# Normalised tiles and scattered rows on ScalarE, folded statistics on VectorE, in a fused two-FFN front

### Which function is being tuned?

```python
x = x + 0.5 * _L0_ffn_ref(_layernorm(x), ...)    # layer 0
x = x + _L0_attn_ref(_layernorm(x), ...)         # layer 1, linear attention
x = x + 0.5 * _L0_ffn_ref(_layernorm(x), ...)    # layer 2, the same weights
x = x + 0.5 * _L1_ffn_ref(_layernorm(x), ...)    # layer 3, 8 experts, top 2
x = x + _L1_attn_ref(_layernorm(x), ...)
x = x + 0.5 * _L1_ffn_ref(_layernorm(x), ...)

def _layernorm(x, axis=-1, eps=1e-05):
    m = jnp.mean(x, axis=axis, keepdims=True)
    v = jnp.var(x, axis=axis, keepdims=True)
    return (x - m) / jnp.sqrt(v + eps)
```

### Which lines change?

ScalarE writes `xn`, `l_xn` and the rows, as scale times x plus shift. VectorE adds `bn_aggr` behind `bn_stats`, which gives mean and variance; GpSimd's `stat` is left with 8 operations, the last of which makes the shift. The rows and `l_xn` of a pass are written later in the list, the routing of the chunk of pass 14 moves by some places, and the preparation of the weights `k1` on ScalarE comes after the first `xn`. GpSimd keeps the tags of the rows (with a semaphore of their own), the scatters and the bias.

```diff
-STATS_OPS = 13
+STATS_OPS = 8
...
-        late = {14: ((1, 2), (1, 3), (1, 4)), 15: ((1, 5), (1, 5), (1, 5)), 13: ((2, 0), (2, 1), (2, 2))}
+        late = {14: ((1, 3), (1, 4), (2, 5)), 15: ((1, 5), (1, 5), (1, 5)), 13: ((2, 0), (2, 1), (2, 2))}
...
-        yield ("l_xn" if layer == 1 else "g_rows"), CHUNK_OF[n], 0
+
+    def rows(n):
+        yield ("l_xn" if n in A_AT else "g_rows"), CHUNK_OF[n], 0
...
         yield from side(n, 2)
+        if n == PASSES - 1:
+            yield from rows(n - 1)
         if n + 1 < PASSES:
             yield "turn_x", n + 1, 0
             yield from ready(n + 2)
         yield "mid", n, 3
         yield from side(n, 3)
+        if 0 < n < PASSES - 1:
+            yield from rows(n - 1)
         if n + 1 < PASSES:
             yield "first", n + 1, 0
...
     yield from turn_y(PASSES - 1)
+    yield from rows(PASSES - 1)
...
+    def normalised(out, t):
+        return nc.scalar.activation(out, b.x[:, t, :], ACT.Identity, bias=b.ln[:, 0, t:t + 1], scale=b.ln[:, 4, t:t + 1])
+
+    def stats_are_in(c, layer):
+        act.wait_ge(s["stat"], STATS_OPS * (STAT_TURN[c, layer] + 1))
...
+        if what == "xn":
+            stats_are_in(CHUNK_OF[c], 0 if c in A_AT else 2)
+            if c > 0:
+                act.wait_ge(s["xt_full"], c)
+            for j in range(CT):
+                ins = normalised(b.xn[:, j, :], CT * CHUNK_OF[c] + j)
+            ins.then_inc(s["xn_ready"], 1)
...
+        elif what == "l_xn":
+            stats_are_in(c, 1)
...
+        elif what == "g_rows":
+            stats_are_in(c, 3)
...
+            for j in range(CT):
+                t = CT * c + j
+                ins = nc.scalar.activation(b.xrow2[:, c % 2, j, :, 0:C], b.x[:, t:t + 1, :].to_broadcast([P, 2, C]),
+                                           ACT.Identity, bias=b.ln[:, 0, t:t + 1], scale=b.ln[:, 4, t:t + 1])
+            ins.then_inc(m["xn_ready"], 1)
...
             for t in range(CT * c, CT * c + CT):
-                nc.vector.bn_stats(b.bn[:, t, :], b.x[:, t, :]).then_inc(b.bn_done, 1)
+                nc.vector.bn_stats(b.bn[:, t, :], b.x[:, t, :]).then_inc(s["bn_part"], 1)
+            v.wait_ge(s["bn_part"], CT * (BN_TURN[c, e] + 1))
+            for t in range(CT * c, CT * c + CT):
+                nc.vector.bn_aggr(b.mv[:, t, :], b.bn[:, t, :]).then_inc(b.bn_done, 1)
```

More of the change, by code:

```diff
@@ L145 @@
 FRONT_SEMS = ["stat", "xn_ready", "xt_full", "x_hi", "x_split", "z_full", "z_hi", "z_split", "y_full", "y_copied",
-              "yt_full", "y_added", "l_xn", "biased", "act_full", "act_free", "dve_full", "dve_free", "den", "inv"]
+              "yt_full", "y_added", "l_xn", "biased", "bn_part", "tagged", "act_full", "act_free", "dve_full", "dve_free", "den", "inv"]
 FFN_XT, FFN_Y, ACT_BANK, DVE_BANK = 4, 5, 6, 7
@@ L340, in front_scalar @@
             src = bank[:, ACT_BANK, :]
-        if what == "turn_x":
+        if what == "xn":
[5 more added lines that the diff above has]
+            ins.then_inc(s["xn_ready"], 1)
+            if c == 0:
+                act.wait_ge(b.loaded["ffn"], 16 * b.n_loads["ffn"])
+                act.wait_ge(b.signs, 5)
+                nc.scalar.activation(b.k1[:, :, :], b.k1u[:, :, :], ACT.Identity, bias=b.sc[:, 12:13],
+                                     scale=b.sc[:, 10:11]).then_inc(b.weights_ready, 1)
+        elif what == "l_xn":
+            stats_are_in(c, 1)
+            if c > 0:
+                act.wait_ge(s["act_full"], ACT_TURN["l_turn", c - 1, 0] + 1)
+            for j in range(CT):
+                ins = normalised(b.l_xn[:, j, :], CT * c + j)
+            ins.then_inc(s["l_xn"], 1)
+        elif what == "g_rows":
+            stats_are_in(c, 3)
+            if c == 0:
+                act.wait_ge(b.cleared, 16 * CLEARS)
+            if c > 1:
+                act.wait_ge(m[f"rows_{(c - 2) % RING}"], 128 * ((c - 2) // RING + 1))
+                act.wait_ge(s["act_full"], ACT_TURN["g_turn", c - 2, 0] + 1)
+            for j in range(CT):
+                t = CT * c + j
+                ins = nc.scalar.activation(b.xrow2[:, c % 2, j, :, 0:C], b.x[:, t:t + 1, :].to_broadcast([P, 2, C]),
+                                           ACT.Identity, bias=b.ln[:, 0, t:t + 1], scale=b.ln[:, 4, t:t + 1])
+            ins.then_inc(m["xn_ready"], 1)
+        elif what == "turn_x":
             act.wait_ge(s["xt_full"], c + 1)
@@ L371, in stat @@
         tiles = slice(CT * c, CT * c + CT)
-        mean, diff, var, spare, r, t = (b.ln[:, k, tiles] for k in range(6))
-        even, odd = b.bn[:, tiles, 0:3], b.bn[:, tiles, 3:6]
+        shift, whole, minus, t, r = (b.ln[:, k, tiles] for k in range(5))
+        mean, var = b.mv[:, tiles, 0], b.mv[:, tiles, 1]
         pool.wait_ge(b.bn_done, CT * (BN_TURN[c, layer] + 1))
-        nc.gpsimd.tensor_tensor(mean, even[:, :, 1], odd[:, :, 1], ALU.add).then_inc(done, 1)
-        nc.gpsimd.tensor_tensor(diff, even[:, :, 1], odd[:, :, 1], ALU.subtract).then_inc(done, 1)
@@ L377, in stat @@
-        nc.gpsimd.tensor_tensor(var, even[:, :, 2], odd[:, :, 2], ALU.add).then_inc(done, 1)
+        nc.gpsimd.tensor_scalar(whole, var, LN_EPS, None, ALU.add).then_inc(done, 1)
+        nc.gpsimd.tensor_scalar(minus, mean, -1.0, None, ALU.mult).then_inc(done, 1)
+        pool.wait_ge(done, n + 2)
+        nc.gpsimd.tensor_tensor(r, whole, b.half_power[:, 0:CT], ALU.pow).then_inc(done, 1)
         pool.wait_ge(done, n + 3)
-        nc.gpsimd.tensor_scalar(mean, mean, 0.5, None, ALU.mult).then_inc(done, 1)
@@ L380, in stat @@
-        nc.gpsimd.tensor_tensor(diff, diff, diff, ALU.mult).then_inc(done, 1)
-        nc.gpsimd.tensor_scalar(var, var, 1.0 / C, LN_EPS, ALU.mult, ALU.add).then_inc(done, 1)
+        nc.gpsimd.tensor_tensor(t, r, r, ALU.mult).then_inc(done, 1)
+        pool.wait_ge(done, n + 4)
+        nc.gpsimd.tensor_tensor(t, t, whole, ALU.mult).then_inc(done, 1)
+        pool.wait_ge(done, n + 5)
+        nc.gpsimd.tensor_scalar(t, t, -0.5, 1.5, ALU.mult, ALU.add).then_inc(done, 1)
         pool.wait_ge(done, n + 6)
-        nc.gpsimd.tensor_scalar(diff, diff, 0.25, None, ALU.mult).then_inc(done, 1)
+        nc.gpsimd.tensor_tensor(r, r, t, ALU.mult).then_inc(done, 1)
@@ L384, in stat @@
         pool.wait_ge(done, n + 7)
[L385 to L400, removed]
+        nc.gpsimd.tensor_tensor(shift, minus, r, ALU.mult).then_inc(done, 1)
     for what, c, e in FRONT:
@@ L405, in front_gpsimd @@
         elif what == "xn":
[L406 to L410, removed]
             if c == 0:
@@ L425, in front_gpsimd @@
         elif what == "l_xn":
[L426 to L430, removed]
             if c == 0:
@@ L441, in front_gpsimd @@
                 pool.wait_ge(m[f"rows_{(c - 2) % RING}"], 128 * ((c - 2) // RING + 1))
[L442 to L446, removed]
             nc.gpsimd.tensor_copy(b.xrow2[:, c % 2, :, :, C].bitcast(U32), b.own_rows[:, CT * c:CT * c + CT, :]
-                                  ).then_inc(m["xn_ready"], 1)
+                                  ).then_inc(s["tagged"], 1)
         elif what == "scatter":
             pool.wait_ge(m["slot"], c + 1)
+            pool.wait_ge(s["tagged"], c + 1)
             pool.wait_ge(m["xn_ready"], c + 1)
@@ L1481, in macaron @@
         b.bn = sb("bn", [P, TILES, 6])
+        b.mv = sb("mv", [P, TILES, 2])
         b.ln = sb("ln", [P, 6, TILES])
@@ L1624, in macaron @@
         b.weights_ready, b.fills, b.zero, b.cleared = (setup[n] for n in ("weights", "fills", "zero", "cleared"))
-        b.x_in = x_in
+        b.x_in, b.signs = x_in, setup["signs"]
         block = ctx.enter_context(nc.Block())
@@ L1655, in _ @@
                 act.dma_start(dst, src).then_inc(b.loaded["ffn"], 16)
[L1656 to L1659, removed]
             front_scalar(act, nc, b, front, moe_a)
```

### Where does the old version spend its time?

The page is one execution under the profiler, slowest core; times in us unless marked ns, Lnnn a source line. Parts: engine busy times, 40 slices in busy tenths (PEclk is TensorE's granted clock), DMA queues, the critical chain, the costliest instruction groups (busy, mean ns, idle before and its releaser), DMA issues.

```text
span 1774.2 us, 32744 instructions
## 1 busy us (share of the span) xinstructions
PE 1429.4 (81%) x9906; PEld 1083.5 (61%) x9906; DVE 1026.7 (58%) x2701; ACT 831.9 (47%) x1417; POOL 692.0 (39%) x1275
## 2 busy tenths in 40 slices
PE   5999977527995368999999999999999884329991
PEld 4777765427995145666666666666666553319991
DVE  3676664331223655778777777887777774422224
ACT  3433322103553234667666666666666652105550
POOL 5887678863553122222211122222121001745551
PEclk9999998758998568999999999999999996559996
DMA  6600000006774301111111100111110000136774
GB/s 197 280 1 1 1 13 25 27 29 188 226 230 144 107 30 51 39 46 44 44 44 44 35 24 30 44 44 44 44 44 16 16 1 10 52 103 212 226 224 147
DMA packets 94846, 138.85 MB, mean 78 GB/s; under 512 B 13955, under 2 KB 71819, under 8 KB 92706
## 3 DMA queue, kind: packets, MB, share of 16 engines
q1 hardware_dynamic: 84050, 120.32, 21.5%
q0 software_dynamic: 9088, 16.88, 2.7%
q10 hardware_dynamic: 1616, 0.53, 0.1%
HBM read 88.71 MB, written 50.79 MB: 79 GB/s over the span
## 4 chain that ended last, share of the span: by engine, by line
PE 47%; DVE 6%; ACT 4%; issue 3%; DMA 3%; POOL 3%; SPq 0%; ACTq 0%; POOLq 0%; DVEq 0%
PE banks L1158 11%; PE banks L1173 11%; PE banks L1133 11%; PE banks L663 4%; PE banks L673 4%; POOL sorted L595 3%; ACT work L1268 3%; PE banks L1180 2%; DVE x L861 2%; PE banks L1139 2%; DVE m_rec L1394 1%; PE banks L1198 1%; DMA shared<-mixed 1%; DVE m_own L1394 1%; ACT q_rec L1263 1%
## 5 line engine op out<-in xcount | busy, mean ns | idle before, releaser
L1268 ACT ACTIVATE work<-banks 128x1024 f32<-128x1024 f32 x384 | 377.7, 1024 | 99.6 <-PE banks L1158 98.7
L1394 DVE TENSOR_REDUCE m_rec<-banks 128x2 fp32r<-128x512 f32 x512 | 335.0, 684 | 74.3 <-PE banks L1133 73.2
L1363 POOL TENSOR_SCALAR parts<-shared,headmask 96x256 fp32r<-96x256 f32 x256 | 117.5, 475 | 463.5 <-PE banks L1139 346.0
L706 ACT ACTIVATE work<-banks,work 128x256 f32<-128x256 f32 x312 | 147.7, 473 | 203.2 <-PE banks L663 203.2
L1133 PE MATMUL banks<-wide,q_rec 96*128 96x512 f32 x512 | 227.9, 453 | 5.3 <-DVE m_rec L1394 4.6
L602 POOL DMA_INDIRECT mixed<-shared,row_index x156 | 153.3, 983 | 168.2 <-DVE shared L836 140.6
L1394 DVE TENSOR_REDUCE m_own<-banks 128x2 fp32r<-128x512 f32 x256 | 170.0, 686 | 49.2 <-PE banks L1133 48.7
L673 PEld LDWEIGHTS banks<-work 128*128 128x128 f32 x1248 | 187.6, 192 | 15.8
L663 PE MATMUL banks<-xn,work 128*128 128x256 f32 x624 | 189.2, 388 | 0.0
L673 PE MATMUL banks<-work 128*128 128x128 f32 x1248 | 188.7, 275 | 0.0
L1158 PE MATMUL banks<-q_rec,wide 128*128 128x256 f32 x1024 | 176.7, 295 | 10.4 <-ACT q_rec L1263 6.5
(11 more groups left out here) (252 smaller groups left out, 2403.4 us busy)
## 6 DMA issues: line engine op xcount, KB each, us to landing
work<-in_experts SPq DMA_DIRECT2D x78, 578.0 KB, 4.0
sorted<-shared SPq DMA_DIRECT2D x16, 1032.0 KB, 17.0
xb<-sorted SPq DMA_DIRECT2D x78, 129.0 KB
shared<-mixed SPq DMA_DIRECT2D x16, 512.0 KB, 3.9
shared<-draft_k SPq DMA_DIRECT2D x48, 128.0 KB, 2.6
shared<-draft_q SPq DMA_DIRECT2D x48, 128.0 KB, 2.6
shared<-draft_rq SPq DMA_DIRECT2D x48, 128.0 KB, 2.6
draft_k<-splits SPq DMA_DIRECT2D x16, 256.0 KB, 2.0
```

Of the source, the lines that this page charges most:

```text
L706: nc.scalar.activation(b.h[:, n % 2, m, :], bank[:, m, 0:SLOTS], ACT.Gelu, bias=b.wb[:, n % DEPTH, 1024 + m:1025 + m]).then_inc(s["z_gelu" ...
L1268: nc.scalar.activation(b.p[:, k.slot("unit", P_SLOTS), :].rearrange("p (a n) -> p a n", a=2), bank[:, st:st + 2, :], ACT.Exp, scale=SCALE) ...
L1363: ins = nc.gpsimd.tensor_scalar(b.k_own[0:QK, 4 * g + h, :], b.k_parts[:, g, 0:SEQ], b.headmask[0:QK, h:h + 1], 1.0, ALU.mult, ALU.mult)
L1394: nc.vector.reduce_max(cols[:, t, at:at + 2 * step:step], src.rearrange("p (a n) -> p a n", a=2), AX.X).then_inc(s["s_free"], 1)
```

### How long did it take before?

| what | value |
|---|---|
| median time | 1776.5 us |
| profiled execution: own time / span | 1776.04 us / 1774.2 us |
| front, from the start to the last scatter | about 401 us |
| 133 to 177 us (first half): busy PE, DVE, ACT, POOL | 40.90, 29.22, 16.03, 32.44 of 44 us |
| the same, granted clock of TensorE | 1.00 |
| 310 to 355 us (second half): busy PE, DVE, ACT, POOL | 26.78, 15.14, 8.69, 37.82 of 45 us |
| the same, granted clock of TensorE | 0.77 |

### Did it help?

The kernel now needs 2.2% more time.

The change makes the kernel slower: 1813.65 us (4 runs, 1811.52 to 1816.47) against 1775.47 us, a ratio of 1.0225 with a 95% interval of 1.0192 to 1.0258. The forecast was slower, but 1788 us; the measured time lies above its range.

What follows compares the result with a forecast made beforehand. TensorE was taken to bound the front's first half (busy 40.9 of 44 us), GpSimd the second (37.8 of 45). 1776.5 plus 52 us loss minus 40 us gain gave about 1788 us, range 1766 to 1808.

Steps and rivals of the forecast that it cites:

- 8 us of lower clock: First half of the front: some 8 us lost at TensorE's lower clock after each stall, beside about 39 us of waits.
- about 7: Passes normalising chunks 2 to 7: growth in us of TensorE's 1.55 us wait, about 39 us over six passes.
- the delay of the relu: First half: relu of the last middle group moves from 104.47 to about 110.6, 6 us later, behind statistics and tiles.
- VectorE's folding: Folding the statistics on VectorE, estimated at 0.7 us, ahead of GpSimd's 3 and ScalarE's four tiles.
- The step that failed on the loss: First half: loss of 52 us, from about 39 of waits, some 8 of lower clock and 5 more.
- the 5 us for the start and three passes with only the extra tiles: First half: the start and three passes that gain only extra ScalarE tiles add 5 us to the loss.
- The step that failed on the gain: Second half: gain of 40 us, 12 over the five passes before the last, 28 in last pass and tail.
- The per-pass figure: Second half: a pass of about 22 us of GpSimd work should still take about 19 us after the change.
- The count: Second half: five passes before the last share the forecast gain of 12 us.
- The last pass and the tail: End of the front: 28 us gained, where the statistics queue behind scatters.

### Why the forecast had the direction and not the size

**The main cause.** In the passes that normalise the first eight chunks, ScalarE waits for statistics that VectorE and GpSimd have only just begun, and the relu for which TensorE waits stands behind those tiles in ScalarE's queue. With these statistics computed one pass earlier and nothing else altered, the kernel took 1766.6 us instead of 1813.65: 47.1 us. The forecast had seen this wait and put it at 39 us in six passes, with 8 us of lower clock: 47 us in all. (Six times its "about 7" would be 42, not 39.) The cause was right, and so was the delay of the relu: in one pass it started 7.6 us behind the end of ScalarE's cast before it (134.10 to 141.73 us) where it had been 1.2 us, so 6.4 us later, for 6 forecast. The place was not quite right. The forecast let TensorE's wait of 1.55 us before the block sums grow by 7; that wait became 1.97 us, and the stall, 5.56 us, came earlier, in the first matmuls of the next pass. That both figures are 47 is in part luck: the run took away seven waits, one more than was priced, and the forecast's figure holds about 1 us a pass for the linear layer's tiles.

**The tiles' own time.** The forecast took ScalarE's four tiles for 1.2 us and VectorE's folding for 0.7; they took 1.65 and 0.38. For the FFN's tiles this is no matter: with them back on GpSimd alone, the kernel took 1768.6 us, nearly the same as with the wait removed and the tiles left.

**The step that failed on the loss.** The loss up to pass 9 came to 64 us, not 52, measured by the start of ScalarE's copy of each pass's output. Passes 1 to 5, with the wait, lost 38 us, about the forecast's rate; by luck, for passes 3 to 5 lost 9.2 to 9.5 each and pass 2 only 2.4. The term that was too small is the 5 us for the start and three passes with only the extra tiles. The start lost 11.6 us, of which about 8 was priced with the six waits, passes 6 to 8, which have the extra tiles and no such wait, lost 10.7, and pass 9, in which the first scattered rows stand where those tiles stood, lost 3.7. The tiles behind this are those of the linear layer, which the forecast took for about 1 us in the passes with the wait. They stand directly ahead of four relus on whose end, by way of VectorE, a matmul group waits. In one such pass of the kernel after that wait was 3.08 us where it had been 1.55, and the group behind it took 3.45 us where it had taken 1.99, at a granted clock of 0.57 where it had been 1.00. Putting these tiles back on GpSimd and to their old place, on top of the earlier statistics, gave 20.4 us (1766.6 to 1746.2).

**The step that failed on the gain.** The forecast was 40 us from pass 9 to the end of the front; the last scatter moved back by 26.4 us against the copy of pass 9. The per-pass figure was right: passes 12 to 14 took 19.3 us each (about 19 forecast, about 22 before). The count was not: the forecast put 12 us on five passes, 10 to 14. Pass 10, which still carries the last of the linear layer, took 27.5 us where it had taken 23.3, and pass 11 took 17.6 where it had taken 15.5, so the five gave 3 us instead of 12. In each of the three other kernels that were run pass 10 took 26.9 to 27.9 us too, so neither the wait for statistics nor the tiles' engine in the first half makes it; what does is open. The last pass and the tail gave 23.4 us (76.3 to 52.9 between the copy of pass 14 and the last scatter's end) where 28 were forecast.

The two errors, 12 us on the loss and 14 us on the gain, make up the 26 us between 1788 and 1813.65. How the gain divides between the rows, the tiles, the shorter statistics and the new order was not tried. That the parts together are worth some 30 us is shown by the last figure on the loss: with both losses of the first half taken away, the kernel takes 1746.2 us, 30 us less than before.

### What carries over to other kernels?

Work that is moved to an idle engine brings its waits into that engine's queue, and everything behind it in the queue waits too: ScalarE was busy 16 of 44 us, a tile took 486 ns where it had taken 786, and the kernel lost 47 us to one kind of wait that a different place in the list removes. So ask of every moved operation when its inputs are ready, and which critical operation stands behind it. Price a delay on the path with what it may do to TensorE's clock, and as a range: here 1.5 us of longer wait cost 3.0 in one pass, where the granted clock fell to 0.57, while with the linear layer's tiles back on GpSimd a wait longer by 2.0 us cost 2.0 in another, with the clock at 1.00.

### What did the runs show of the hardware that was not expected?

TensorE's eight block-sum matmuls took 1.99 us behind an idle stretch of 1.54 us (granted clock 1.00). Behind one of 3.08 us they took 3.45 us in one pass of the kernel after (0.57) and 3.62 and 3.78 us in two others (0.54 and 0.50). With the statistics one pass earlier they took 2.77 us in one pass behind 3.07 us (0.69). With the linear layer's tiles back as well they took 1.99 us behind 3.50 us (1.00). So the length of the idle stretch before them does not settle their time.

GpSimd's time for the same tile was not the same in two forms of the instruction. As "subtract, multiply" with two pointer operands it took 786 ns for 128x128 before; as "multiply, add" it took 450 ns when the FFN tiles were put back on GpSimd, here in that run's groups:

```profile
L435 POOL TENSOR_SCALAR xn<-x,ln 128x128 f32<-128x128 f32 x32 | 14.0, 450 | 0.9
```

The shapes and the engine are the same. No run altered the form alone, so what else plays a part is open.
